# One core, decoder layer: router run in two parts, last residual behind the last scan, last state added by VectorE, odd tiles combined by TensorE

## The diff under test

It does five things. (1) In the last batch the B broadcasts are issued ahead of other TensorE work, and the residual and its statistics come behind the last scan instead of ahead of it. (2) The last step's product with C and its two sums go from GpSimd to VectorE. (3) The router works on tiles 0 to 5 (`KNOWN`) while batch 3 is finished, and on tiles 6 and 7 when their logits come; batch 3's second layer norm is applied by VectorE, with no shift made by GpSimd. (4) Expert 5 is loaded behind the last scan, expert 7 when the attention product and 30 states are done, expert 6 behind the last state. (5) At the end every odd tile is combined by TensorE, as the residual by the identity plus each pick's rows by a diagonal matrix of weights, which ScalarE makes during slots 4 to 11; ScalarE issues half of the loads, and the last even tile is normalised by VectorE.

```diff
+            sp.wait_ge(scanned, 2 * STEPS)
+            load_expert(EARLY)
+            sp.wait_ge(attn_ps, B)
+            sp.wait_ge(y_sum, STEPS - 2)
+            load_expert(NE - 1)
             sp.wait_ge(y_sum, STEPS)
-            sp.wait_ge(attn_ps, B)
-            for e in range(EARLY, NE):
+            for e in range(EARLY + 1, NE - 1):
                 load_expert(e)
             keep_x2(B - 1)
...
+            def add_last_state():
+                g, b = STEPS - 1, B - 1
+                dve.wait_ge(scanned, 2 * STEPS)
+                dve.wait_ge(ld_c[g % CR], 16 * (g // CR + 1))
+                link(dve.tensor_tensor(states[:, g % ST], states[:, g % ST], c_rows[:, g % CR].rearrange(
+                    "p n (o s) -> p n o s", o=1).broadcast_to([P, 2, HALVES, S]), ALU.mult))
+                link(dve.tensor_tensor(states[:, g % ST, 0], states[:, g % ST, 0], states[:, g % ST, 1], ALU.add))
+                dve.wait_ge(y_sum, g)
+                dve.tensor_tensor(y_sb[:, b % 2], y_sb[:, b % 2], states[:, g % ST, 0], ALU.add).then_inc(y_sum, 1)
...
+            def apply_last_norm():
+                dve.wait_ge(rstd_rdy, 2 * B)
+                for q in range(QC):
+                    at = 2 * (B - 1) + q
+                    ins = dve.tensor_scalar(x_sb[:, at], x_sb[:, at], mv[:, 1, q, 0:1], rstd[:, 1, q:q + 1],
+                                            ALU.subtract, ALU.mult)
+                ins.then_inc(x2_rdy, 1)
+
+            add_last_state()
+            dve.wait_ge(psT_taken, taken["logit", B - 2])
+            dve.wait_ge(consts_b, 1)
+            link(dve.memset(picks_b, 0.0))
+            shift_logits(0, KNOWN)
+            gating(B - 1)
+            gate_output(B - 1)
+            add_gated(B - 1)
+            largest(0, 0, KNOWN)
+            apply_last_norm()
+            pick_experts(0, KNOWN)
+            take_logits(B - 1)
+            dve.wait_ge(psT_taken, taken["logit", B - 1])
+            shift_logits(KNOWN, NT)
+            take_ranks(0, 0, KNOWN)
+            largest(1, KNOWN, NT)
+            pick_experts(KNOWN, NT)
+            link(tiles_and_places(0, KNOWN))
+            mark_places(0, 0, KNOWN)
...
             def combine(t):
+                at = 2 * t
                 dve.wait_ge(ld_z[t], 32)
                 for i in range(TOPK):
-                    for q in range(QC):
-                        at = 2 * t + q
-                        ins = dve.scalar_tensor_tensor(out=x_sb[:, at], in0=z_rows[i][:, at], scalar=top_val[:, at, i:i + 1],
-                                                       in1=x_sb[:, at], op0=ALU.mult, op1=ALU.add)
-                    link(ins)
-                norm_stats(2 * B + t, tiles(t), t % 2)
+                    link(dve.scalar_tensor_tensor(out=x_sb[:, at], in0=z_rows[i][:, at], scalar=top_val[:, at, i:i + 1],
+                                                  in1=x_sb[:, at], op0=ALU.mult, op1=ALU.add))
+                dve.wait_ge(z_sum, t + 1)
+                norm_stats(2 * B + t, lambda q: psS[:, t, 0:HID] if q else x_sb[:, at], t % 2)
...
+            def combine(t):
+                at = 2 * t + 1
+                pe.wait_ge(ld_z[t], 32)
+                pe.matmul(psS[:, t, 0:HID], ident[:], x_sb[:, at], start=True, stop=False)
+                for i in range(TOPK):
+                    ins = pe.matmul(psS[:, t, 0:HID], w_diag[:, TOPK * t + i], z_rows[i][:, at], start=False,
+                                    stop=(i == TOPK - 1))
+                ins.then_inc(z_sum, 1)
```

More of the change, by code:

```diff
@@ L107, in decoder_layer @@
     EARLY = 5
+    KNOWN = NT - QC
     SPARE = SLOTS * P
@@ L260, in decoder_layer @@
         assert at <= bf_flat.shape[1]
+        w_diag = probT[:].rearrange("p j h n -> p (j h) n")
         in_slot, at = carve(x_in[:, 0].rearrange("p q n -> p (q n)"), 0, PICKS, SLOTS)
@@ L279, in two, with z_plane @@
             return bank.rearrange("p (k n) -> p k n", k=2)
+        def z_plane(i):
+            return z_out[SPARE + i * T:SPARE + (i + 1) * T, :].rearrange("(t p) n -> p t n", p=P)
         def head_of(G, r):
@@ L405, in _ @@
             for t in range(NT // QC):
-                for i in range(TOPK):
-                    z_plane = z_out[SPARE + i * T:SPARE + (i + 1) * T, :].rearrange("(t p) n -> p t n", p=P)
-                    sp.dma_start(z_rows[i][:, 2 * t:2 * t + 2, :], z_plane[:, 2 * t:2 * t + 2, :]).then_inc(ld_z[t], 16)
+                sp.dma_start(z_rows[0][:, 2 * t:2 * t + 2, :], z_plane(0)[:, 2 * t:2 * t + 2, :]).then_inc(ld_z[t], 16)
             for t in range(NT):
-                sp.wait_ge(final_rdy, t + 1)
+                if t == NT - 2:
+                    sp.wait_ge(last_rdy, 1)
+                else:
+                    sp.wait_ge(final_rdy, min(t + 1, NT - 1))
                 sp.dma_start(
@@ L464, in inverse_deviation, with inverse_deviation_only @@
                 pool.tensor_tensor(shift[:, n], shift[:, n], rstd[:, n], ALU.mult).then_inc(rstd_rdy, 1)
+            def inverse_deviation_only(k, n):
+                pool.wait_ge(var_rdy, k + 1)
+                link(pool.tensor_scalar(rstd[:, n], mv[:, n, :, 1], LN_EPS, None, ALU.add))
+                pool.tensor_tensor(rstd[:, n], rstd[:, n], exponent[:], ALU.pow).then_inc(rstd_rdy, 1)
             def multiply_c(g):
@@ L491, in _ @@
                         inverse_deviation(2 * (b - 1), 0, x1_rdy, b - 1)
-                    multiply_c(NP * b + m)
+                    if NP * b + m < STEPS - 1:
+                        multiply_c(NP * b + m)
                     if m == 1 and b > 0:
@@ L496, in _ @@
                         inverse_deviation(2 * (b - 1) + 1, 1, x2_rdy, b - 1)
-                    elif m == NP - 2 and b == B - 1:
+                    elif m == NP - 1 and b == B - 1:
                         inverse_deviation(2 * b, 0, x1_rdy, b)
@@ L513, in _ @@
                         pool.wait_ge(consts_b, 1)
-            inverse_deviation(2 * B - 1, 1, x2_rdy, B - 1)
+            pool.wait_ge(x2_rdy, B - 1)
+            inverse_deviation_only(2 * B - 1, 1)
             pool.wait_ge(in_slot_rdy, 1)
@@ L741, in _, with shifted_exponentials @@
             half_tanh(B - 1)
-            normalise_rows(2 * B - 1, tiles(B - 1), 1, x2_rdy, 1)
+            def shifted_exponentials(part, lo, hi):
+                act.wait_ge(shifted, part + 1)
+                act.activation(probs[:, lo:hi], probs[:, lo:hi], ACT.Exp).then_inc(lexp_rdy, 1)
+            shifted_exponentials(0, 0, KNOWN)
             take_x2T(B - 1)
-            act.wait_ge(shifted, 1)
-            act.activation(probs[:], probs[:], ACT.Exp).then_inc(lexp_rdy, 1)
+            shifted_exponentials(1, KNOWN, NT)
             act.wait_ge(in_slot_rdy, 1)
@@ L770, in take_y, with weight_diagonal @@
                 act.copy(y_rows[:, s % YG], y_bank(s)).then_inc(y_rdy, 1)
+            def weight_diagonal(t, i):
+                at = 2 * t + 1
+                act.activation(w_diag[:, TOPK * t + i], ident[:], ACT.Identity,
+                               scale=top_val[:, at, i:i + 1]).then_inc(diag_rdy, 1)
             take_rows(0)
@@ L778, in _, with final_norm @@
                     take_y(s - 1)
+                if 4 <= s < 4 + TOPK * NT // QC:
+                    weight_diagonal(*divmod(s - 4, TOPK))
             take_y(SLOTS - 1)
+            for i in range(YG):
+                act.wait_ge(z_stored[i], 16 * len(range(i, SLOTS, YG)))
             for t in range(NT // QC):
-                normalise_rows(2 * B + t, tiles(t), t % 2, final_rdy, 2)
+                act.dma_start(z_rows[1][:, 2 * t:2 * t + 2, :], z_plane(1)[:, 2 * t:2 * t + 2, :]).then_inc(ld_z[t], 16)
+            def final_norm(t):
+                n = t % 2
+                act.wait_ge(rstd_rdy, 2 * B + t + 1)
+                if t < NT // QC - 1:
+                    act.activation(x_sb[:, 2 * t], x_sb[:, 2 * t], ACT.Identity, bias=shift[:, n, 0:1], scale=rstd[:, n, 0:1])
+                act.activation(x_sb[:, 2 * t + 1], psS[:, t, 0:HID], ACT.Identity, bias=shift[:, n, 1:2],
+                               scale=rstd[:, n, 1:2]).then_inc(final_rdy, 2 if t < NT // QC - 1 else 1)
+            for t in range(NT // QC):
+                final_norm(t)
         @block.vector
@@ L944, in _ @@
                             take_logits(f)
-                        if b == B - 1:
-                            residual(b)
                     elif m == 7:
[L948 to L954, removed]
-            def per_expert(view):
-                return view.rearrange("p (t o) -> p t o", o=1).broadcast_to([P, NT, NE])
@@ L959, in router @@
[L959 to L971, removed]
+                        residual(b)
@@ new lines, in shift_logits, with largest @@
+            def shift_logits(lo, hi):
+                link(dve.tensor_reduce(small[:, 0, lo:hi], logits[:, lo:hi], AX_X, ALU.max))
+                dve.tensor_tensor(probs[:, lo:hi], logits[:, lo:hi], per_expert(small[:, 0, lo:hi]),
```

(114 more changed lines are left out.)

5 lines of the change are left out of this document (3 added, 2 removed).

## What the kernel has to compute

```
x = layernorm(x + attention(x))                      # Wq, Wk, Wv, Wo
# state space: u, delta, B, C come from ctx; z = x of the line above
state = state * exp(delta * A) + (delta * u) * B_t   # 256 steps, 16 states a channel
y = (sum over states of state * C_t + D * u) * silu(x)
x = layernorm(x + y)
probs = softmax(x @ w_router); top_vals, top_idx = top_k(probs, 2)
h_e = silu(x @ w_gate[e] * 0.5) * (x @ w_up[e]) @ w_down[e] * 0.25
x = layernorm(x + sum over the two picks of top_val * h_e)
```

## Baseline

| what | value |
|---|---|
| time, median of 3 (lowest, highest) | 465.44 us (462.02, 465.58) |
| profiled execution: its time, its span | 466.0 us, 464.1 us |
| busy share PE, DVE, ACT, POOL | 70%, 52%, 46%, 50% |
| last step's scan to the first expert matmul | 265.03 to 302.34 us |
| last scatter issued to the end of the span | 440.51 to 464.1 us |
| granted TensorE clock, mean of the span | 0.842 |

### One profiled run, no edit

The page is one execution under the profiler, slowest core; times in us unless marked ns, Lnnn a source line. Parts: engine busy times, 40 slices in busy tenths (PEclk is TensorE's granted clock), DMA queues, the critical chain, the costliest instruction groups (busy, mean ns, idle before and its releaser), DMA issues. The chain is left out here.

```text
span 464.1 us, 5473 instructions
## 1 busy us (share of the span) xinstructions
PE 326.5 (70%) x1703; PEld 197.0 (42%) x1703; DVE 239.7 (52%) x416; ACT 215.4 (46%) x491; POOL 233.9 (50%) x226
## 2 busy tenths in 40 slices
PE   5991258776786868685875402199999999999800
PEld 3440234444343624463443302046666666666500
DVE  4025644879777887879697434512222222222244
ACT  2237686784878767885777101032222222222102
POOL 2021318579988898879977650303333333332214
PEclk9996595999599976999599555579999999999965
DMA  6002001116301351025112638011111111111062
GB/s 183 16 3 95 23 1 33 36 30 170 89 31 49 96 174 47 23 69 181 48 47 65 228 124 306 19 28 41 51 47 46 47 45 47 44 42 40 24 192 90
DMA packets 29437, 34.45 MB, mean 74 GB/s; under 512 B 4058, under 2 KB 23810, under 8 KB 29410
## 3 DMA queue, kind: packets, MB, share of 16 engines
q1 hardware_dynamic: 27202, 28.07, 19.4%
q0 software_dynamic: 2208, 6.03, 4.4%
HBM read 28.92 MB, written 5.18 MB: 73 GB/s over the span
## 5 line engine op out<-in xcount | busy, mean ns | idle before, releaser
L469 POOL TENSOR_TENSOR experts<-experts,c_rows 128x1024 f32<-128x1024 f32 x32 | 76.3, 2383 | 43.4 <-DVE experts L862 43.2
L1388 PE MATMUL psS<-experts,delta 128*128 x184 | 88.8, 607 | 0.5 <-ACT delta L756 0.5
L862 DVE TENSOR_TENSOR_SCAN experts<-experts,psD 128x512 f32<-128x512 f32 x64 | 74.3, 1202 | 0.0
L530 POOL DMA_INDIRECT z_out<-delta,row_out x23 | 22.7, 988 | 91.0 <-ACT delta L770 91.0
L621 ACT ACTIVATE experts<-delta,A_sb 128x255 f32<-128x255 f32 x128 | 54.7, 516 | 2.4 <-DVE du L837 2.2
L1036 DVE COPY u_sb<-psD 128x512 f32<-128x512 f32 x23 | 15.9, 691 | 68.7 <-PE psD L1398 68.7
L1211 PE MATMUL psT<-ident,probs_at 128*128 128x128 f32 x192 | 36.1, 319 | 21.4 <-ACT probT L661 21.4
L853 DVE TENSOR_TENSOR psD<-du,psD 128x512 f32<-128x512 f32 x64 | 41.5, 687 | 12.6 <-PE psD L1170 12.1
L480 POOL TENSOR_TENSOR y_sb<-y_sb,experts 128x512 f32<-128x512 f32 x32 | 40.6, 1268 | 13.3 <-ACT y_sb L609 10.9
L1388 PEld LDWEIGHTS psS<-experts,delta 128*128 128x128 f32 x184 | 34.0, 195 | 25.3 <-issue 24.2
L472 POOL TENSOR_TENSOR experts<-experts 128x512 f32<-128x512 f32 x32 | 41.2, 1288 | 2.5
(11 more groups left out here) (207 smaller groups left out, 530.1 us busy)
## 6 DMA issues: line engine op xcount, KB each, us to landing
c_rows<-c_dram SPq DMA_DIRECT2D x32, 256.0 KB, 3.4
experts<-in_L_ffn_w_gate_dram SPq DMA_DIRECT2D x8, 512.0 KB, 5.9
experts<-in_L_ffn_w_up_dram SPq DMA_DIRECT2D x8, 512.0 KB, 6.9
experts<-in_L_ffn_w_down_dram SPq DMA_DIRECT2D x8, 512.0 KB, 8.2
x_in<-in_x_dram SPq DMA_DIRECT2D x4, 256.0 KB, 5.5
x_rows<-x_sb SPq DMA_DIRECT2D x4, 256.0 KB, 2.5
probs_at<-z_out SPq DMA_DIRECT2D x4, 256.0 KB, 4.3
c_rows<-z_out SPq DMA_DIRECT2D x4, 256.0 KB, 5.6
```

Source lines behind the costliest of these rows:

```text
L469: pool.tensor_tensor(states[:, g % ST], states[:, g % ST], c_rows[:, g % CR].rearrange("p n (o s) -> p n o s", o=1).broadcast_to([P, 2, HA ...
L862: dve.tensor_tensor_scan(states[:, g % ST, n].rearrange("p h s -> p (h s)"), dA[:, g % DA, n].rearrange("p h s -> p (h s)"), psD[:, n, :], ...
L1388: ins = pe.matmul(psS[:, bank, :], xgT[:, s % 2, k, :], gate_up_of(bass.ds(e, 1), i)[:, k, :], start=(k == 0), stop=(k == FC - 1))
```

## Expected

Two serial stretches, last scan to first gather and behind the last scatter, were taken to set the gain; the 23 TensorE-bound slots between only move. Sum: 465.4 - 7.0 - 3.4 = 455.0 us, range 451.5 to 459.5.

## Measured

The kernel now needs 1.4% less time.

The changed kernel takes 457.68 us (median of 4, 456.61 to 458.05) against 464.51 us for the kernel before in the same series (462.02 to 465.58): ratio 0.9857, 95% interval 0.9809 to 0.9904, about 6.6 us faster. The profiled executions have spans of 456.2 and 464.1 us.

A forecast was written before the change was run, and what follows sets the result against it.

The forecast's parts named there:

- the end behind the last scatter: From first combine to the end of the last normalisation, 14.7 us before: forecast to save about 3.4 us.
- Ahead of the slots the total: Last scan to first gather: the expert slots were forecast to start 7.0 us earlier altogether.
- Gating of y: Last step: with the scan in VectorE's idle time, gating starts near 268.3 instead of 273.08, 4.8 us saved.
- Norm and drop of two small operations: After gating: VectorE norm about 0.7 us for ScalarE's 1.09, GpSimd drops two of four small operations; 0.9 us saved.
- Router: From logits to ranks: 5.1 us become 3.8 with six tiles done before, 1.3 us saved; ranks to gather about even.
- loads issued on two engines: At the end: issuing the loads on two engines was forecast to save 0.5 us.
- first tile pair: First of four pairs at the end: one tile on TensorE, about 2.1 us instead of 2.8, 0.7 saved.
- the other three: Remaining three tile pairs at the end: each about 2.1 us instead of 2.8, 2.1 us gained together.
- last chain: Last chain of 2.9 us at the end: its last normalisation halves to 0.55 us, 0.5 us saved.
- stores behind it: At the very end: two stores wait together, forecast to give 0.4 us back.
- The rival with a longer half clock: Expert stage keeps half clock several microseconds longer, returning rows bound the tail; 7 us lost, 462 us; within 1%: 0.08.
- The earlier weights: Expert slots: the weights start loading earlier too and should not be waited for; no size given.

## Review

### Why the prediction was right, and where its sum was off

The forecast was 455.0 us with a range of 451.5 to 459.5; the time is 457.68 us. Direction and range held; the gain is about 7 us and not 10.4. The largest miss is one term, the end behind the last scatter, 2.8 us too large. Ahead of the slots the total held, in part by luck.

- **The main cause.** The kernel is faster because the serial stretch between the attention product of the last batch and the first gathered rows became shorter; the 23 expert slots behind it only moved (142.4 us before, 142.7 after). Of the 7.9 us between the spans of the two traces, 1.4 lie in the attention product, 3.1 between the statistics and the gating, 0.9 in the norm, 1.8 in the router, 0.6 at the end, and 0.3 came from ahead of all this. Taking back the whole last step (scan ahead of the residual, last state on VectorE, broadcasts first) brought the time to 462.03 us, ratio 0.9954 to the kernel before where the change has 0.9857, intervals apart; that is about two thirds of the gain, and by the stretches 1.4 and 3.1 us of the 7.9. With the router back in one part alone 459.02 us, ratio 0.9901, an interval that overlaps the change's; there the stretch from logits to gather shows the price, 1.8 us.
- **Gating of y (the product of the state space output with the gate) 4.8 us earlier: right by luck.** It moved by 4.83 us (273.08 to 268.25), but not as forecast. The forecast left the residual at 262 us and had VectorE's last state and ScalarE's tanh both ready for a gating near 268.3. The residual came 1.7 us earlier, 1.39 of it at equal granted clock from issuing the B broadcasts first, a gain that the forecast did not count. And the chain from the statistics to the tanh was 1.7 us longer (3.4 us for 1.8 until ScalarE's norm starts), because GpSimd's small operations ran beside VectorE's product with C and its sums, a cost that the forecast did not count either. From the end of the statistics to the gating 9.14 us became 6.02; behind a residual at 262.14 us, as the forecast had it, that gives a gating at 269.96 us.
- **Two edits that partly stand in for each other.** Putting back the scan's place alone cost 1.33 us, putting back the last state alone 1.05 us, both together 3.0 (9.05 us from statistics to gating for 6.02). With the scan put back VectorE's own work sets the gating, with the last state put back GpSimd's sums do, and with both edits in place the path through GpSimd's small operations and ScalarE's norm and tanh does.
- **Norm and drop of two small operations, 0.9 us.** Measured 0.94 us from gating to the end of the norm, and the same in every kernel that kept both; they were not taken apart.
- **Router, 1.3 us: more, and at another place.** Measured 1.79 us from last logits to first gather; with the router in one part 14.61 us passed again instead of 12.83. The forecast put its gain ahead of the ranks (5.1 us to 3.8) and none behind. Ahead of the first use of the late tiles' ranks it was 0.52 us (5.12 to 4.60): TensorE had them at 281.05, but VectorE was marking the early tiles' places until 282.3. Behind it was 1.27 us, of which 0.88 is marking that was done already (3.11 us of it before, 2.23 after). In all the slots were forecast 7.0 us earlier and came 7.55 earlier (298.08 to 290.53).
- **The end, 3.4 us: the term that was mis-sized.** It measured 0.6 us between the two traces, and with the end alone put back the stretch was 23.10 us against 23.02. In parts, forecast and measured: loads issued on two engines 0.5 gained, 1.04 lost; first tile pair 0.7 gained, 0.73 lost (3.36 us to 4.09); the other three 2.1 gained, 2.40 gained; last chain 0.5 gained, 0.52 gained; stores behind it 0.4 lost, 0.58 lost. (Its four pairs of 2.8 us and chain of 2.9 also make 14.1 us, not the 14.7 that it read: the first pair took 3.36.)
- **What the end's first pair met.** The forecast missed at the first pair of tiles. It landed 4.52 us behind the issue instead of 3.48; over all traces 3.99 to 4.52 with two queues, 3.48 and 3.54 with one. With two queues all eight loads were issued in 2.0 us instead of 3.9, and in the second microsecond behind the first issue 92 to 146 GB/s moved, with one queue 204 and 231; that the later pairs' loads held up the first is argued from this, not tried alone. And the forecast let TensorE's three products run beside VectorE's two in no extra time; after 7.6 idle us they ran at the granted clock of 0.50, took 2.9 us, and VectorE waited 2.10 us. With 15 unused matmuls in the idle time the clock stayed at 1.00, and first combine to first statistics fell from 3.10 to 1.74 us.
- **The rival with a longer half clock** in the expert slots did not come: the stretch from first gather to last scatter was 0.2 us longer, and over eight traces it had 141.4 to 142.9 us. The earlier weights were not waited for, neither before nor after; what their place alone is worth was not tried.

The Trainium skill, "DMA: Bandwidth & Descriptors", section "Issuing engines are not separate DMA queues", says that transfers of several issuing engines run on the same 16 DMA engines and interleave, so that only issue time is saved. That the split bought only issue time and no earlier landing agrees with it.

### What to carry to other kernels

Compare a chain from mark to mark, and where TensorE is in the chain, compare traces with the same granted clock: the same code took 9.57 to 11.32 us here by the clock alone. Before adding gains up, ask which other chain joins at the same wait: here two edits together gave 3.0 us and each taken back cost 1.33 or 1.05. Price work given to an idle TensorE at the clock that it will be granted after the idle time (0.50 here), and count the first piece in full, since nothing runs ahead of it. Where loads are used pair by pair, look at when the first pair lands: here one queue in order of use brought it in 3.5 us and two queues in 4.0 to 4.5.

### What was not expected of the hardware

GpSimd's operations on 128x2 elements are stretched by VectorE operations with both inputs in SBUF: 1.03, 0.66 and 1.13 us beside a product of 1024 columns and two sums of 512, against 0.22, 0.22 and 0.71 us beside a multiply into PSUM and a scan. It goes the other way too: with the last state on GpSimd VectorE's product of 512 columns took 1.02 us instead of 0.69, and with the whole last step put back a VectorE subtraction of 48 columns, 0.21 us otherwise, took 2.23 us beside GpSimd's product with C:

```profile
267.30 2.34 POOL L484 TENSOR_TENSOR experts<-experts,c_rows 128x1024 f32<-128x1024 f32 x1 [1.82 <-DVE experts L901]
267.47 2.23 DVE L1004 TENSOR_TENSOR wT<-logits,wT 128x48 f32<-128x48 f32 x1
```

The Trainium skill, "SBUF — State Buffer", section "Who interferes with whom", says that a VectorE instruction with two SBUF inputs contends with a GpSimd instruction that reads SBUF; these rows agree.
